# A mixture-of-experts kernel on one core: router logits taken by linearity during the preceding graph convolution, and result stores moved to SyncE's queue

### What does this kernel compute?

```python
x = gcn_conv(relu(gcn_conv(layernorm(x), W1, b1)), W2, b2) + x   # conv 2: 128 -> 256 columns
tokens = layernorm(x)
logits = tokens @ router_w.T                     # 8 experts
rw, re = top_k(softmax(logits), 2);  rw = rw / rw.sum()
out = tokens
for e in range(8):
    y = gelu(tokens @ w1[e] + b1[e]) @ w2[e] + b2[e]
    out = out + combine[:, e] * y
x = x + out
```

### Which lines change?

The logit of a node is (x · w − mean(x) · sum(w)) · rstd, and x is `xs` + dinv · (`acc` @ `gw2`). So the first term's known part, `xs @ rw`, is worked out during conv 2's turns 4 to 54 (one item a turn: 49 node tiles, then `gw2` itself, then the sums of `rw`), and the rest comes from eight more columns of the projection, `gw2 @ rw`. `choose` takes the two best of the logit without the factor rstd; the differences `lead` are multiplied by rstd once, at slot 58. `choose` no longer needs `normalise`. The flips of normalised rows and their logits are gone.

The schedule moves: groups 0, 1 and now 2 are projected ahead of slot 0 (group 1 wholly behind turn 100, group 2 between conv 2 and slot 0), with their sums alternating between two banks; the residuals of groups 0 and 1, 14 in all, stand on ScalarE behind slot 6. `ranks(g)` now waits for `queue(g-1, 0)`. SyncE stores slot i-9 right behind its load of slot i, in place of ScalarE's store of slot i-3.

```diff
-                        SUMS_AT = {2: 0, 3: 9, 4: 21, 5: 34, 6: 45}
+                        SUMS_AT = {3: 5, 4: 18, 5: 32, 6: 45}
...
-                        CHOOSE = {13: (2, 0, 2), **{f + 15 + k: (g, k, k + 1) for g, f in SUMS_AT.items() if g > 2 for k in range(2)}}
-                        RANK = {13 if g == 2 else f + 16: g for g, f in SUMS_AT.items()}
-                        PLACE = {14 if g == 2 else f + 18: g for g, f in SUMS_AT.items()}
-                        QUEUE = {(15 if g == 2 else f + 19) + k: (g, k) for g, f in SUMS_AT.items() for k in range(2)}
...
+                        MOMENTS = {f + 8 + 3 * k: (g, k) for g, f in SUMS_AT.items() for k in range(2)}
+                        CHOOSE = {f + 9 + k: (g, k) for g, f in SUMS_AT.items() for k in range(2)}
+                        RANK = {2: 2, **{f + 11: g for g, f in SUMS_AT.items()}}
+                        NORMAL = {f + 12 + k: (g * GT + 4 * k, min(g * GT + 4 * k + 4, (g + 1) * GT)) for g, f in SUMS_AT.items() for k in range(2)}
+                        PLACE = {3: 2, **{f + 14: g for g, f in SUMS_AT.items()}}
+                        QUEUE = {**{3 * (g - 1) + g // 2 + k: (g, k) for g in (1, 2) for k in range(2)},
+                                 **{f + 15 + k: (g, k) for g, f in SUMS_AT.items() for k in range(2)}}
...
-                        LINKS = 52
+                        LINKS = 62
...
+                            def store(i):
+                                sp.wait_ge(s_y.sem, s_y.base + i + 1)
+                                sp.dma_start(y_tiles[i], yb[i % YB]).then_inc(s_left_y[i % YB].sem, 16)
...
+                                if i >= XB + 3:
+                                    store(i - XB - 3)
...
+                            if 0 <= q - LEARN - 1 < ITEMS:
+                                even_flip(a, q - LEARN - 1)
...
-                                if i >= 3:
-                                    store(i - 3)
...
+                                if i == FIRST_FULL - 1:
+                                    for n in range(2 * GT):
+                                        residual(a, n)
...
                         def upright(t, n):
-                            if n >= GT:
-                                t.wait_ge(s_summed.sem, s_summed.base + n)
-                            elif n:
-                                t.wait_ge(s_evened.sem, s_evened.base + n)
+                            if n >= 2:
+                                t.wait_ge(s_summed.sem, s_summed.base + n - 1)
                             t.transpose(upright_place(n), acc[:, n, :], ident[:]).then_inc(s_upright.sem, 1)
...
+                        def project_group(t, g):
+                            for n in range(g * GT, (g + 1) * GT + 1):
+                                if n < (g + 1) * GT:
+                                    upright(t, n)
+                                if n > g * GT:
+                                    project(t, n - 1)
...
                         def ranks(t, g):
                             t.wait_ge(s_sel.sem, s_sel.base + g + 1)
+                            if g:
+                                t.wait_ge(s_counted.sem, s_counted.base + g)
...
+                            if 0 <= n < ITEMS:
+                                flip(t, n)
+                            if 1 <= n <= ITEMS:
+                                logits(t, n - 1)
...
+                            if q == LAST_TURN - 5:
...
+                                project_group(t, 0)
+                            if q == LAST_TURN - 3:
                                 ranks(t, 0)
+                                project_group(t, 1)
                             if q == LAST_TURN - 1:
...
+                                ranks(t, 1)
...
-                            router(t, 1)
-                            ranks(t, 1)
+                            project_group(t, 2)
...
+                            v.scalar_tensor_tensor(of_node[:, n, :], logit_place(n), dinv[:, n:n + 1], of_node[:, n, :],
+                                                   ALU.mult, ALU.add).then_inc(c.sem, c.up())
...
                             if q == LAST_TURN - 4:
                                 moments(v, c, 0, 0)
+                                choose(v, c, 0, 0)
+                                choose(v, c, 0, 1)
                                 moments(v, c, 0, 1)
...
                             if q == LAST_TURN - 3:
...
+                                normalise_group(v, 0)
+                                place(v, c, 0)
+                                queue(v, c, 0, 0)
+                                for n in range(GT, 2 * GT):
                                     add_sums(v, c, n)
                             if q == LAST_TURN - 2:
...
+                                moments(v, c, 1, 0)
+                                choose(v, c, 1, 0)
+                                choose(v, c, 1, 1)
+                                moments(v, c, 1, 1)
                             if q == LAST_TURN - 1:
...
+                                normalise_group(v, 1)
+                                place(v, c, 1)
                                 queue(v, c, 0, 1)
...
+                            for n in range(2 * GT, 3 * GT):
+                                add_sums(v, c, n)
+                            moments(v, c, 2, 0)
+                            choose(v, c, 2, 0)
+                            choose(v, c, 2, 1)
+                            moments(v, c, 2, 1)
+                            normalise_group(v, 2)
```

More of the change, by code:

```diff
@@ L983, in logits @@
-                        def logits(t, q):
-                            t.wait_ge(s_flat.sem, s_flat.base + q + 1)
-                            if q % PAIRS == 0 and q:
-                                t.wait_ge(s_counted.sem, s_counted.base + q // PAIRS)
-                            for j, n in enumerate(pair(q)):
-                                for k in range(KD):
-                                    m = t.matmul(raw_place[:, n % GT * EXPERTS:(n % GT + 1) * EXPERTS], xnt[q % 2][:, (j * KD + k) * P:(j * KD + k + 1) * P], rw[:, k, :],
-                                                 start=(k == 0), stop=(k == KD - 1))
-                            m.then_inc(s_logit.sem, 1)
@@ L993, in router @@
[L993 to L998 removed]
+                            t.matmul(both_place(n), xat[n % 4][:], gw2[:], start=True, stop=True).then_inc(s_mapped.sem, 1)
+                        def project_group(t, g):
[4 more added lines that the diff above has]
+                                    project(t, n - 1)
@@ new lines, in flip, with logits @@
+                        def flip(t, n):
+                            if n >= 2:
+                                t.wait_ge(s_flat.sem, s_flat.base + n - 1)
+                            rows = xs[:, n, :] if n < NT else gw2[:]
+                            for k in range(KD):
+                                m = t.transpose(flip_place(n)[:, k * P:(k + 1) * P], rows[:, k * P:(k + 1) * P], ident[:])
+                            m.then_inc(s_flip.sem, 1)
+                        def logits(t, n):
+                            t.wait_ge(s_flat.sem, s_flat.base + n + 1)
+                            for k in range(KD):
+                                m = t.matmul(known_place[:, n * EXPERTS:(n + 1) * EXPERTS], xft[n % 2][:, k * P:(k + 1) * P], rw[:, k, :],
+                                             start=(k == 0), stop=(k == KD - 1))
+                            m.then_inc(s_logit.sem, 1)
@@ L1000, in ranks, with weight_sums @@
+                        def weight_sums(t):
+                            for k in range(KD):
+                                m = t.matmul(known_place[:, ITEMS * EXPERTS:], every, rw[:, k, :], start=(k == 0), stop=(k == KD - 1))
+                            m.then_inc(s_logit.sem, 1)
                         def ranks(t, g):
                             t.wait_ge(s_sel.sem, s_sel.base + g + 1)
+                            if g:
+                                t.wait_ge(s_counted.sem, s_counted.base + g)
@@ L1355, in readdress @@
                                     v.tensor_reduce(down_by[:, w], later, AX, ALU.add).then_inc(c.sem, c.up())
-                            moments(v, c, 1, 0)
-                            moments(v, c, 1, 1)
-                            for n in range(GT, 2 * GT):
-                                normalise(v, n)
-                            choose(v, c, 1, 0)
-                            choose(v, c, 1, 1)
-                            place(v, c, 1)
-                            queue(v, c, 1, 0)
-                            queue(v, c, 1, 1)
+                            for n in range(2 * GT, 3 * GT):
[5 more added lines that the diff above has]
+                            normalise_group(v, 2)
                             for i in range(SLOTS + 2):
```

173 lines of the change are left out of this document (71 added, 102 removed).

### Where does the old version spend its time?

How to read it: one execution, slowest core, us unless ns; L and a number is a source line. 1 busy time by engine, 2 the same in 40 slices (tenths; PEclk the granted TensorE clock), 3 DMA queues, 4 the chain that set the end, 5 groups by cost and what they waited for, 6 DMA issues and landing times. The chain is left out here.

```text
span 4398.0 us, 48675 instructions
## 1 busy us (share of the span) xinstructions
PE 2724.8 (62%) x12600; PEld 2171.8 (49%) x12600; DVE 2137.8 (49%) x4305; ACT 1112.2 (25%) x2832; POOL 2600.9 (59%) x2731
## 2 busy tenths in 40 slices
PE   5333333333333333334788899867777778767998
PEld 4333333333333333333677544456666666656776
DVE  7322222223322222223456544468888888874566
ACT  6111111111001101111344322144444444425222
POOL 6677777777677777777333322077777777752000
PEclk9656655665556555666799999978788887875999
DMA  4411111112211111111468654444444444440000
GB/s 128 114 53 53 53 53 53 53 53 67 77 53 53 53 53 53 53 53 53 133 205 256 199 203 189 163 135 140 135 140 136 139 137 135 141 125 25 17 21 21
DMA packets 217304, 437.04 MB, mean 99 GB/s; under 512 B 54180, under 2 KB 128292, under 8 KB 210245
## 3 DMA queue, kind: packets, MB, share of 16 engines
q0 software_dynamic: 102016, 246.46, 19.7%
q1 hardware_dynamic: 69044, 137.00, 8.8%
q10 hardware_dynamic: 45968, 50.31, 4.0%
HBM read 332.04 MB, written 107.31 MB: 100 GB/s over the span
## 5 line engine op out<-in xcount | busy, mean ns | idle before, releaser
L1413 POOL DMA_INDIRECT ring<-t_gcn,idx x1564 | 1479.8, 946 | 497.4 <-issue 476.7
L1487 PE MATMUL psum<-ring,big 128*128 x3328 | 751.1, 418 | 1223.9 <-SPq L1423 1215.2
L1487 PEld LDWEIGHTS psum<-ring,big 128*128 128x128 f32 x3328 | 700.0, 321 | 1276.0 <-issue 1276.0
L1799 POOL DMA_INDIRECT xs_ring<-t_msg,idx x832 | 800.8, 962 | 380.5 <-issue 250.3
L1519 DVE TENSOR_TENSOR big<-big,psum 128x1024 f32 x208 | 254.0, 1221 | 1430.9 <-PE psum L1487 1430.2
L1446 ACT COPY psum<-zero_sum 128x1024 f32<-128x1024 f32 x208 | 211.0, 1015 | 1739.9 <-DVE big L1519 1722.0
L1932 PE MATMUL psum<-xs_ring,a_hot 128*128 128x264 f32 x1456 | 413.5, 445 | 0.0
L1932 PEld LDWEIGHTS psum<-xs_ring,a_hot 128*128 128x128 f32 x1456 | 334.5, 230 | 77.0
L1686 PE MATMUL psum<-big,a_xnt 128*128 128x512 f32 x784 | 354.6, 595 | 0.5 <-ACT a_xnt L1658 0.5
L222 DVE TENSOR_TENSOR big<-dloc,psum 128x1024 f32<-128x1024 f32 x208 | 252.4, 1214 | 4.3 <-PEq L705 4.3
L2065 DVE TENSOR_TENSOR xs_ring<-xs_ring,psum 128x2048 f32<-128x2048 f32 x104 | 235.9, 2269 | 0.8 <-ACT psum L1858 0.8
(11 more groups left out here) (435 smaller groups left out, 4368.6 us busy)
## 6 DMA issues: line engine op xcount, KB each, us to landing
t_msg<-a_rows SPq DMA_DIRECT2D x49, 1056.0 KB, 4.0
big<-t_w ACTq DMA_DIRECT2D x105, 256.0 KB, 3.4
a_near<-t_near SPq DMA_DIRECT2D x52, 512.0 KB, 4.1
ring<-t_gcn,idx POOLq DMA_INDIRECT x1564, 2.5
ring<-t_tok SPq DMA_DIRECT2D x105, 128.0 KB, 3.0
t_y<-ring ACTq DMA_DIRECT2D x105, 128.0 KB, 3.5
xs_ring<-t_msg,idx POOLq DMA_INDIRECT x832
xs_ring<-in_x SPq DMA_DIRECT2D x7, 896.0 KB, 11.4
```

The lines of the kernel that those rows point to most:

```text
L1413: g.indirect_dma_start(out=ring[:, p % HALF_RING * 8 + j, :], out_offset=None, in_=t_gcn[conv], in_offset=bass.IndirectOffsetOnAxis(ap=idx ...
L1487: m = t.matmul(opened[:, bass.ds(to[j], ROW_BYTES)].bitcast(F32), hot[q % 2][:, j, :], ring_bytes[:, bass.ds(at[j], ROW_BYTES)].bitcast(F3 ...
L1799: g.indirect_dma_start(out=ring[:, slot, :, :].rearrange("p h c -> p (h c)"), out_offset=None, in_=t_msg, in_offset=bass.IndirectOffsetOnA ...
```

### What were the times without the change?

| | us |
|---|---|
| median of the runs (lowest, highest) | 4405.02 (4402.37, 4407.53) |
| profiled execution, its own time | 4399.84 |
| its span in the profile | 4398.0 |
| conv 2's last turn added (VectorE, L1519) | ends at 2130.26 |
| TensorE's turn of slot 0, of slot 104 | starts at 2149.18, 2454.84 |

### What was predicted before the run?

The prediction took GpSimd's pace to bound conv 2 and TensorE's the expert loop, except at row waits. Slot 9 at 2184.5 plus 226 (209.1 + 13 + 4) gave 2410.5, 44 us less: 4361, own range 4348 to 4374, range 4340 to 4386.

### Faster or slower?

Change in run time: -1.4%.

| | before | after |
|---|---|---|
| median of 4 runs each (lowest, highest), us | 4406.27 (4402.37, 4408.32) | 4343.01 (4341.75, 4344.53) |
| ratio with its 95% interval | | 0.9858 (0.9841 to 0.9875) |
| profiled execution, own time | 4399.84 | 4342.85 |
| its span | 4398.0 | 4341.1 |
| slot 9 starts | 2181.91 | 2187.12 |

The change is faster by 1.4%.

The account below looks back on a forecast made before the run.

Parts of the forecast that it names:

- Work in conv 2 at nothing: Conv 2's turns: the added TensorE items cost nothing, lying in 6.23 us of idling each turn.
- Turns end later: End of conv 2: the last turn's addition ends at 2135.2 instead of 2130.26, 5 us later.
- The walk to slot 9: Turn 98 to slot 9, step by step: slot 9 starts at 2184.5, 2.6 us later than before.
- the new wait at `ranks(2)`: TensorE behind slot 2: there at 2155.5, it waits for `queue(1, 0)`, which raises its semaphore at 2159.0.
- The chain: Projections in a row ahead of slot 0: 1.8 us a tile, between 1.4 at full clock and 2.05 at low.
- The first rival: Front and transfers both hide: 12 + 2.6 us at the front, 9 of the 13, near 4340; chance 0.17.
- The stores at nothing: Expert loop: `leave(i)` waits for a store issued five slots, 10 us, earlier; landing is far shorter, so no cost.
- signs of being wrong: Slot 9 far from 2184, load waits over the loop, VectorE waiting on DMA, or conv 2 turns over 10.0 us.
- The rival with the held gates: SyncE held at gates delays stores and `leave`, 7.5 us each: 4391 at four gates, 4376 at two; chance 0.12.
- The transfers at 13 us: Slots 9 to 104: crowded transfers beside scatters and weight pieces, limit 305 GB/s, cost 13 us, from 0 to 25.
- the 4 for VectorE: Slots 9 to 104: VectorE's bursts cost 4 us; four slots in a row ask 9.5 us where TensorE gives 8.
- The fourth rival: Loop bound by transfers: mean stays at 219 GB/s, 285 us from slot 9, time 4420; chance 0.05.

Follow-up runs that it names:

- e7: Kernel after with both parts of group 1's `queue` moved ahead of slot 0, in place of slots 0 and 1: 4337.03 us, ratio 0.9846.
- e6: Kernel after with the 14 residuals of groups 0 and 1 moved from behind slot 6 to one behind each of slots 66 to 79: 4335.35 us, ratio 0.9841.
- e2: Kernel before with only the stores moved to SyncE, nine slots behind its loads: 4396.72 us, ratio 0.9987 to before.
- e5: Kernel after with every store of the loop issued twice, the second to a tensor nothing reads: 4348.44 us, ratio 0.987.
- e11: Kernel after with every store of the loop issued three times, the copies read by nothing: 4383.97 us, ratio 0.9946.
- e1: Kernel after with the stores given back to ScalarE, slot i-3's behind slot i: 4344.65 us, ratio 0.9869.
- e9: Kernel after with residuals behind slots 66 to 79, group 1's `queue` ahead of slot 0, and products ahead of the waiting transposes: 4327.48 us, ratio 0.9822.
- e3: Kernel after with groups 3 to 6 projected later, in places near those of before: 4364.42 us, ratio 0.9915.
- e10: Kernel after with groups 3 to 6 projected later and TensorE's router work put back in 28 slots, unread: 4375.76 us, ratio 0.9928.
- e4: Kernel after with TensorE's router work put back, unread, in the 28 slots with a projection: 4352.68 us, ratio 0.9886.

### Why was the prediction right and where it was not?

**Work in conv 2 at nothing: right.** TensorE's 35 us more in 400 us of conv 2 leave GpSimd's 302 as they were. **Turns end later: right in direction.** The last addition of conv 2 ends at 2138.0 (VectorE, 2136.78 and 1.22), 7.7 later than before; forecast were 5, to 2135.2. 1.9 of the 7.7 were there when turn 98 started (2066.32, before 2064.41); two traces of one kernel could differ by that much.

**The walk to slot 9: right to 2.6 us, by its own steps.** Slot 0 at 2151.1 (forecast 2147.5), the new wait at `ranks(2)` 4.66 us (3.5), slot 7 at 2175.35 (2173.2), the wait behind the residuals with slot 8 at 2183.57 (2180.3). e7 and e6 each took one of the two waits away, and the rows show it gone. The chain was 2.06 us a tile and not 1.8. The first rival, near 4340, had the right number by luck, with the wrong mechanism in its larger half: it saved 14.6 us at the front, where nothing hid, and 9 in the loop, where in truth 12.7 were saved.

**The stores at nothing: nearly right.** e2 is 2 to 10 us faster than before, and the traces say some 3. The prediction's room of 10 us for a store was not always enough: `leave` waits 3.74 us for one in after, at slot 77, which stood among its signs of being wrong, and cost nothing beyond TensorE's own wait there. The rival with the held gates had the hold right and its price wrong: in e2 `leave` is held 7.91 us, and none of the rival's 7.5 us came on top, since TensorE waits for the same gate.

**The transfers at 13 us: this is the term that was mis-sized.** With the 4 for VectorE it made 17 over the 209.1 of TensorE's work; measured were 4.2 for both. "The most that a stretch of 10 us shows is 305" is a reading of what the loop asked for, and I took it for what the engines can give; after moves 371 over 28 us, and e5 and e11 show 331 and 335 as a mean. The excess is in slots 49 to 77, where group 6's scatters run: 64.1 us against 59.3 of TensorE's work (28 × 2.03, three projections, one set of ranks), 4.8 more; elsewhere the sum of rows was 0.6 too long. TensorE waited for no load of rows there but the one behind the gate of slot 77. At that gate the prediction had no wait, with 34.9 us from group 6's first scatter to the slot; it was 38.7 (2306.57 to 2345.22), more than 18 slots of 2.03 cover. Whether crowding stretched it is not shown: it was 35.7 to 38.7 in after, e1 and e6 to e9, which carry the same load. The prediction also said that with separate queues this term would be near nothing and the time some 13 us less. The time came out 12.65 less on the profiled execution, yet not for that reason: with the stores on ScalarE's queue (e1) the loop is 214.0. The fourth rival, transfers as the bound, needed a limit under 231 GB/s.

**Where the gain came from: the order of the groups as much as the new logits.** The prediction had 233.9 − 209.1 = 24.8 us of TensorE's work and 39 us of waits go down to 17, and counted only slots 21 and 77 among the waits for rows. Of the 56.4 us between slots 0 and 104 the table gives some 23 to the order of the groups. The router's work on TensorE has some 16 (12 in 28 tiles by the table, 4.0 in 7 by rows), group 2's projections ahead of slot 0 have 3.8, and the waits for normalised rows, which the new logits do without, 10.8 by their row. So the order is worth more than the work removed, and about as much as work and waits together, of which the waits are read and not tried. The sum came out near because the old waits and the new places were both read in the profile of before; it did not see that less work in a slot by itself would have opened new waits at slots 35 and 49 (e3), which the earlier places then closed.

That the time lies inside the range owes to the range: 4343 is below the forecast's own 4348, in the part taken in for the first rival.

**Open.** 2.9 of the 21.5 us between e10 and before, and the 10.8 that are only read; why slot 35 still waits 4.22 us in e10; and why e4 regains 2 us in slots 49 to 77. How the stores' new queue acts together with the late order was not tried.

### What carries over to other kernels?

Distances in a schedule written out by hand are counted in slots, but what they must cover is counted in microseconds: whoever takes work out of the slots must move the producers earlier in the same step, or the saved time comes back as waits. The busiest window of a profile shows what was asked for; to learn what the transfers bear, issue one of them twice or three times to a place that nothing reads, and look where the mean stops to rise. And when a wait goes, the small blocks that were parked in its shadow (fourteen residuals, one `queue`) become the next waits: spread them first, with the reordered chain they were worth a quarter as much as the whole change.

### What did the runs show of the hardware that was not expected?

The mean busy share of the DMA engines can read above 1.00: 1.03 at 371 GB/s and 1.05 at 373, in stretches with loads, stores and scatters. A share over 1.00 cannot be literal, so such a figure is not exact. Loads and stores without scatters stood at 330 GB/s with a share of 1.00 in e5, some 40 GB/s less than with scatters; why was not tried. A further 12.4 MB behind slot 9, at a share of 0.87, cost 5.5 us, the next 12.4 MB 30.0. A store held behind a gate holds the engine that needs its place, 7.91 us in e2, and costs nothing where the slots wait for the same gate. And the projection chain did not come under 1.8 us a tile when VectorE was taken out of it: with the clock at the low of its two levels TensorE's own transpose and product are the longest part.
